# A two-layer graph network on one core: source rows recomputed from x[src], h[src] and a table of last edges, with two edge loops in place of three stages

## The chip, the cores and the metric

The kernel runs on one core of a Trainium2 chip. The metric is the device time of one execution in microseconds (us), lower is better. The engines are named as in the profile: PE (TensorE), ACT (ScalarE), DVE (VectorE), POOL (GpSimd) and SP (SyncE). PEld is the weight load of PE. Each has its own queue of instructions, and they wait for one another on semaphores.

## The reference, cut to what matters

x has N = 100000 rows of D = 128 floats. There are E = 25000 edges (src, dst), sorted by dst, so the edges of one target lie next to each other. Most nodes are the target of no edge.

```python
h = relu(layernorm(x))
# layer 0: edge MLP with batch norm, mean over the edges of a target, node MLP
he  = elu(batchnorm(concat([h[src], edge_attr]) @ W1 + b1))
agg = segment_sum(he, dst) / max(count, 1)
x   = x + elu(batchnorm(concat([h, agg]) @ W2 + b2))
# layer 1: attention over the edges of a target, 8 heads of 16
h   = relu(layernorm(x))
s   = dot(q(h)[dst], k(h)[src]) / 4          # per head
out = segment_sum(softmax_over_target(s) * v(h)[src], dst)
x   = x + out @ Wo.T + bo
```

Layer 1 needs the updated row x of both ends of each edge. Rows of targets take agg into account; a node without an incoming edge has agg = 0.

## The kernel before, in words

Nodes go through in 49 chunks of 2048 rows (NCH), edges in 50 chunks of 500 (ECH, CE), each as 4 tiles of 125 edges (TE, TP). One array in SBUF (`store`) holds 128 x 500 values per edge chunk and is rewritten from stage to stage; everything else goes through small rings of buffers. The work is a row of blocks. A block has one program per engine, and no engine begins the next block before all have ended this one, POOL and SP with them. I call them by letters here.

- **Preparation** (L212 to L346): indices, masks and weights are loaded and transposed.
- **A** (L396 to L572): layer norm and Gram matrix of the nodes, and beside it the edge MLP: POOL gathers x[src] by indirect DMAs (`fetches`, L382), each of 125 rows of 512 bytes, DVE normalises (L442, L462), ACT and PE do the rest.
- **C** (L622 to L687): ELU and a forward scan over the edges (L684). POOL gathers the first 14 chunks of x[dst] (`target_rows`, L607, its DMA L614).
- **E** (L694 to L841): the backward scan that spreads a target's mean to its edges (L744). POOL gathers the other 36 chunks of x[dst], which SP also stores to xd_d (L710).
- **F** (L868 to L926): the constants of the second batch norm. SP loads the first node rows.
- **G** (L950 to L1043): the node output for all nodes, without agg, in 196 groups of 512 rows; POOL has nothing to do. DVE per group: L975 (1.5 on average), L983, L989, L995.
- **H** (L1070 to L1212): the updated rows of the targets, x1 = x[dst] + elu(...), stored to x1_d and scattered into out (`puts`, L1056, its DMA L1065); their queries are stored to q_d.
- **K** (L1228 to L1372): POOL gathers the updated source rows from out (L391), DVE takes bo away (L1270), normalises them (L1289); PE makes keys and scores, and DVE the running maximum (L1307). Scores and maxima go to s_d and m_d.
- **I** (L1384 to L1529): weights, values, two scans (L1511, L1512), the output product, and the scatter into out (L1065).

The order within an engine is written out by hand: `pipelined` (L47) runs iteration n of a block as the list of steps in the order given, step (lag, f) on chunk n - lag. So an engine waits at the first step that is not ready, and all that stands behind it waits too. ACT loads a table of functions when it changes between square root and exponential (L181, L1102 in H).

Of the kernel before, what the change touches and what calls it, by code (L numbers as in the profile page):

```python
# [27 lines left out]
T = 16  # L28
# [57 lines left out]
def program(nc, x, src, dst, edge_attr, W1, b1, g1, be1, W2, b2, g2, be2, Wq, bq, Wk, bk, Wv, bv, Wo, bo, out):  # L86
# [5 lines left out]
    s_d = nc.dram_tensor("s_d", (ECH, 128, CE), f32, kind="Internal").ap()  # L92
    m_d = nc.dram_tensor("m_d", (ECH, 128, CE + 1), f32, kind="Internal").ap()
# [4 lines left out]
    with ctx:  # L98
# [30 lines left out]
        scai = sb("scai", [TP, NT], i32)  # L129
        tailc = sb("tailc", [TP, NT])  # L130
# [69 lines left out]
        CO, TA, NTA, INV, TCV, ZE, ON = range(7)  # L200
        row = store[0:1, PAD + 256 * 20:PAD + 256 * 20 + 512]
# [10 lines left out]
        with nc.Block() as block:  # L212
            @block.sync
            def _(sp):
# [16 lines left out]
                sp.dma_start(stay_d.rearrange("(r e) -> r e", e=ROWE), stay_b).then_inc(rows_st, 16)  # L231
                for c in range(2, 4):
                    load_nodes(sp, c, c)
                sp.wait_ge(rows_st, 80)

            @block.scalar
            def _(act):
                for w, a in ((w1a, W1[0:D, :]), (w1b, W1[D:2 * D, :]), (w2a, W2[0:D, :]), (w2b, W2[D:2 * D, :]),
                             (wraw[0], Wq), (wraw[1], Wk), (wraw[2], Wv), (wraw[3], Wo)):
                    act.dma_start(w, a).then_inc(load_w, 16)  # L240
# [5 lines left out]
            def _(pool):  # L246
                nc.gpsimd.memset(ident[:, :], 0.0)
# [15 lines left out]
            def _(dve):  # L263
# [16 lines left out]
                nc.vector.memset(zrow[:, :], 0.0)  # L280
                nc.vector.memset(ones_b[:, :], 1.0)
# [77 lines left out]
        b_load, b_attr = ([sem(f"b_{n}{k}") for k in range(4)] for n in ("load", "attr"))  # L359
# [35 lines left out]

        with nc.Block() as block:  # L396
            gx, ea = ([tiles(b) for b in buf[q:q + 4]] for q in (0, 4))
            hT, eT = ([b[:, 0:CE] for b in buf[q:q + 2]] for q in (8, 10))
# [3 lines left out]
            def _(sp):  # L402
# [10 lines left out]
                pipelined(sp, NCH, [(0, load), (2, load_attributes, ECH)])  # L413

            @block.vector
            def _(dve):
# [41 lines left out]
                def edge_normalize(c, k):  # L458
                    s = k % 2
                    dve.wait_ge(b_rs, c + 1)  # L460
                    for t in range(TE):
                        last = nc.vector.tensor_scalar(gx[k][:, t, :], gx[k][:, t, :], lnm[s][0:TP, T + t:T + t + 1],  # L462
                                                       ln[s][0:TP, RS, T + t:T + t + 1], ALU.subtract, ALU.mult)
                    last.then_inc(b_norm, 1)
# [30 lines left out]
            def _(pool):  # L495
                release(of_preparation)

                def free(c, k):
                    pool.wait_ge(b_tr, nth(c, 4))
                indexed(ECH, *fetches(pool, srci, x, gx, free, b_load))  # L500

            @block.scalar
            def _(act):
# [22 lines left out]
                def evacuate(c, k):  # L526
# [3 lines left out]
                    nc.scalar.activation(hT[s], pT[s][:, 0:CE], ACT.Relu)  # L530
# [11 lines left out]
            def _(pe):  # L542
# [13 lines left out]
                def transpose(c, k):  # L556
# [4 lines left out]
                    for src_t, to in ((gx[k], pT[s]), (ea[k], pA[s])):  # L561
# [4 lines left out]
                def project(c, k):  # L566
# [3 lines left out]
                    nc.tensor.matmul(pU[s][:, 0:CE], w1a[:, :], hT[s], start=True, stop=False)  # L570
# [18 lines left out]
        e_rows = [sem(f"e_rows{k}") for k in range(4)]  # L589
# [32 lines left out]
        with nc.Block() as block:  # L622
# [15 lines left out]
            def _(pool):  # L638
                target_rows(pool, 0, AHEAD)

# [10 lines left out]
            def _(act):  # L651
                act.sem_inc(c_exp, 4)
# [41 lines left out]
        with nc.Block() as block:  # L694
            @block.gpsimd
            def _(pool):
                release(of_scan)
                target_rows(pool, AHEAD, ECH)

            @block.sync  # L700
            def _(sp):
# [9 lines left out]
                pipelined(sp, ECH, [(0, load), (1, keep)])  # L711
# [4 lines left out]
            def _(dve):  # L716
# [43 lines left out]
                def keep_last(c, k):  # L760

                    dve.wait_ge(e_tr, c + 1)
                    nc.vector.scalar_tensor_tensor(pair[k][:, :, 128:256], pA[k % 2][0:TP, :].rearrange("p (t f) -> p t f", t=TE),
# [8 lines left out]
            def _(act):  # L772
                def normalize(c, k):
# [94 lines left out]
        with nc.Block() as block:  # L868
            @block.sync
            def _(sp):  # L870
                for m in range(SLOTS):
                    load_half(sp, m, m)

# [76 lines left out]
        with nc.Block() as block:  # L950
# [46 lines left out]

            @block.scalar
            def _(act):
                def normalize(n, k):  # L1000
# [49 lines left out]
        h_xd, h_keep, h_scat, h_qst = ([sem(f"h_{n}{k}") for k in range(4)] for n in ("xd", "keep", "scat", "qst"))  # L1050
        h_exp, h_z, h_idx, h_cut, h_sums, h_sq, h_var, h_std, h_rs = (
            sem("h_" + n) for n in ("exp", "z", "idx", "cut", "sums", "sq", "var", "std", "rs"))
        h_elu, h_tr, h_x1, h_o, h_norm, h_back, h_ht, h_q, h_put = (
            sem("h_" + n) for n in ("elu", "tr", "x1", "o", "norm", "back", "ht", "q", "put"))
# [15 lines left out]
        with nc.Block() as block:  # L1070
            xe, z, hT = ([b[:, 0:CE] for b in buf[q:q + 2]] for q in (0, 2, 4))
            hd = [tiles(b) for b in buf[6:8]]
            qo = [b[:, 0:CE] for b in buf[8:12]]
            xd, x1, ob = ([tiles(b) for b in spare[q:q + 4]] for q in (0, 4, 8))
            pX, pT, pQ = (bank[q:q + 2] for q in (0, 2, 4))

            @block.sync
            def _(sp):
                def load(c, k):
                    sp.wait_ge(h_tr, nth(c, 4))  # L1080
                    sp.dma_start(xd[k], edge_rows(xd_d, c)).then_inc(h_xd[k], 16)

                def keep_rows(c, k):
                    sp.wait_ge(h_o, nth(c))
                    sp.dma_start(edge_rows(x1_d, c), ob[k]).then_inc(h_keep[k], 16)

                def keep_queries(c, k):
                    sp.wait_ge(h_put, nth(c))
# [465 lines left out]
```

## Time and profile before

| what | value |
|---|---|
| median of 3 runs | 2288.19 us (2287.97 to 2292.19) |
| the profiled execution's own time | 2268.06 us |
| its span, first to last instruction | 2266.3 us |
| mean granted clock of TensorE | 0.866 |
| busy PE / DVE / ACT / POOL | 73% / 80% / 61% / 58% |
| DMA moved | 373.48 MB |

The span is what the profiler saw between the first and the last instruction; the profiled execution took 1.8 us more than its span and was 20.1 us below the median of the three runs. Busy shares are of the span. A stage whose engines are all far from 100% is held up by a wait or by the issue of DMAs, which is not counted as busy.

### The profile page before, as it was taken

To read this page: it belongs to the slowest core of one execution; us is meant where nothing else is said; L and a number is where in the kernel's file an instruction comes from. 1 tells how busy PE (TensorE), PEld (TensorE's weight loads), DVE (VectorE), ACT (ScalarE), POOL (GpSimd) and SP (SyncE) were. 2 spreads that over 40 slices of the span, in tenths; PEclk is the share of its full clock that TensorE was granted. 3 is DMA by queue.
4 is the path that set the end of the run, shared out by engine and by line. 5 is a ranking of instruction groups with operands and counts; after the bars stand their busy time and mean duration, and the time that the engine had idled before them with its cause. 6 is when DMAs were issued, how large, how long until landed. Compare 5 with 4: busy or idle time off the path is not lost. (4 is left out here: it accounts for less than half of the span.)

```text
span 2266.3 us, 32585 instructions
## 1 busy us (share of the span) xinstructions
PE 1665.5 (73%) x8368; PEld 1124.9 (50%) x8368; DVE 1819.9 (80%) x5917; ACT 1372.4 (61%) x2963; POOL 1312.7 (58%) x1010
## 2 busy tenths in 40 slices
PE   2888888427999899999985666643665667878872
PEld 2776776104666566666655454531222223766662
DVE  6999998897888599999986666644776777988881
ACT  3999999664666599999975666631222223333330
POOL 3666666587888100000004887878888870888887
PEclk9999999657999999999997889875767777898886
DMA  5766674025554377777753555552455556555541
GB/s 170 223 215 206 217 219 147 24 55 143 151 152 135 106 241 260 259 259 259 257 199 105 162 160 161 159 150 72 138 155 150 151 146 197 165 156 146 154 131 39
DMA packets 296173, 373.48 MB, mean 165 GB/s; under 512 B 73065, under 2 KB 249681, under 8 KB 289717
## 3 DMA queue, kind: packets, MB, share of 16 engines
q1 hardware_dynamic: 213252, 308.66, 42.5%
q0 software_dynamic: 80000, 62.14, 11.3%
q8 instruction: 71, 1.16, 0.2%
q10 hardware_dynamic: 2736, 0.60, 0.1%
q14 instruction: 114, 0.93, 0.1%
HBM read 231.98 MB, written 141.23 MB: 165 GB/s over the span
## 5 line engine op out<-in xcount | busy, mean ns | idle before, releaser
L1065 POOL DMA_INDIRECT out_rows<-xp,scai x200 | 248.5, 1242 | 527.6 <-DVE xp L1185 470.4
L1065 POOL DMA_INDIRECT out_rows<-bufs,scai x200 | 277.5, 1387 | 118.0 <-ACT bufs L1439 59.5
L391 POOL DMA_INDIRECT bufs<-in_x,srci x200 | 242.5, 1212 | 146.6 <-PE bank L563 67.4
L391 POOL DMA_INDIRECT xa<-out_rows,srci x200 | 276.2, 1381 | 66.6 <-issue 55.8
L181 ACT ACTIVATE ln<-ln,epsc 125x4 f32<-125x4 f32 (+1 forms) x202 | 56.8, 293 | 300.6 <-DVE ln L176 300.5
L552 PE MATMUL bank<-hn 128*128 128x129 f32 x1568 | 190.3, 280 | 61.3 <-ACT hn L519 58.6
L1033 PE MATMUL bank<-bufs,w2s 128*128 128x512 f32 x392 | 215.8, 632 | 18.7 <-DVE bufs L989 18.6
L552 PEld LDWEIGHTS bank<-hn 128*128 128x128 f32 x1568 | 181.0, 193 | 72.6 <-ACT hn L519 69.7
L1140 PE MATMUL bank<-ident,bufs 128*125 128x128 f32 x400 | 98.2, 334 | 122.2 <-DMA xa<-xd_d 118.6
L614 POOL DMA_INDIRECT xa<-in_x,dsti x104 | 138.6, 1332 | 54.7 <-issue 31.1
L1323 PE MATMUL bank<-ident,xa 125*128 125x125 f32 x200 | 42.5, 350 | 152.2 <-DVE xa L1289 152.2
L1140 PEld LDWEIGHTS bank<-ident,bufs 128*125 128x125 f32 x400 | 75.7, 235 | 158.5 <-issue 122.2
L1040 PEld LDWEIGHTS bank<-ident,bufs 128*128 128x128 f32 x784 | 97.7, 141 | 104.5 <-issue 101.8
L614 POOL DMA_INDIRECT hn<-in_x,dsti x96 | 127.9, 1332 | 34.2 <-issue 34.2
L989 DVE SCALAR_TENSOR_TENSOR bufs<-bank,bn,bufs 128x512 f32<-128x512 f32 x196 | 145.2, 741 | 0.1
L1016 ACT ACTIVATE bufs<-bank,bn 128x512 f32<-128x512 f32 x196 | 137.1, 699 | 1.1 <-PE bank L1033 1.0
L1439 ACT COPY bufs<-bank 125x512 f32<-125x512 f32 x50 | 29.2, 584 | 170.0 <-DMA out_rows<-bufs,scai 162.2
L516 ACT ACTIVATE hn<-xa,nmr,rstd 128x128 f32<-128x128 f32 x325 | 127.7, 480 | 6.7 <-DVE nmr L434 6.1
L516 ACT ACTIVATE hn<-xp,nmr,rstd 128x128 f32<-128x128 f32 x312 | 122.6, 480 | 4.6 <-DVE nmr L434 4.2
L1270 DVE TENSOR_TENSOR xa<-xa,bob 125x512 f32<-125x512 f32 x50 | 34.6, 693 | 110.8 <-DMA xa<-out_rows,srci 110.8
L1026 PE MATMUL bank<-ident,hn 128*128 128x128 f32 x784 | 118.9, 275 | 4.1 <-ACT hn L1004 2.2
L1011 ACT ACTIVATE bufs<-bank 128x512 f32<-128x512 f32 x196 | 119.0, 607 | 1.8 <-PE bank L1026 1.8
(250 smaller groups left out, 5050.7 us busy)
## 6 DMA issues: line engine op xcount, KB each, us to landing
xa<-in_x SPq DMA_DIRECT2D x25, 1024.0 KB
xa<-in_x SPq DMA_DIRECT2D x50, 512.0 KB, 4.4
xp<-in_x SPq DMA_DIRECT2D x24, 1024.0 KB
xp<-in_x SPq DMA_DIRECT2D x48, 512.0 KB, 4.5
out_rows<-xa SPq DMA_DIRECT2D x48, 512.0 KB, 2.9
out_rows<-xp SPq DMA_DIRECT2D x48, 512.0 KB, 2.9
m_d<-hn SPq DMA_DIRECT2D x50, 250.5 KB, 3.2
hn<-m_d SPq DMA_DIRECT2D x50, 250.5 KB, 3.2
```

What stands on the lines that cost most here:

```text
L391: nc.gpsimd.indirect_dma_start(dest[k][:, t, :], None, table[:, :], bass.IndirectOffsetOnAxis(ap=index[:, col:col + 1], axis=0)).then_inc( ...
L516: nc.scalar.activation(hn[s][:, j, 0:128], xin[k][:, j, :], ACT.Relu, scale=rstd[:, ds(c * T + j, 1)], bias=nmr[:, ds(c * T + j, 1)])
L552: last = nc.tensor.matmul(gram_h, hn[s][:, j, 0:128], hn[s][:, j, 0:129], start=False, stop=last_chunk and j == T - 1)
L614: nc.gpsimd.indirect_dma_start(gx[c % RING][:, t, :], None, x[:, :], bass.IndirectOffsetOnAxis(ap=dsti[:, col:col + 1], axis=0)).then_inc( ...
L989: nc.vector.scalar_tensor_tensor(wv[n % 4][:, :], pY[n % 3][:, :], bn[:, T2O:T2O + 1], xe[n % 4][:, :], ALU.add, ALU.max).then_inc(g_elu, 1)
L1011: nc.scalar.activation(hT[n % 4][:, :], pT[n % 2][:, :], ACT.Relu).then_inc(g_ht, 1)
L1016: nc.scalar.activation(xe[n % 4][:, :], pY[n % 3][:, :], ACT.Exp, bias=bn[:, T2:T2 + 1]).then_inc(g_exp, 1)
L1026: last = nc.tensor.transpose(pT[n % 2][:, t * 128:(t + 1) * 128], hn[n // 4 % 2][:, 4 * (n % 4) + t, 0:128], ident[:, :])
L1033: nc.tensor.matmul(pY[n % 3][:, :], w2s[:, :], hT[n % 4][:, :], start=True, stop=True).then_inc(g_y, 1)
L1040: last = nc.tensor.transpose(pO[n % 3][:, t * 128:(t + 1) * 128], wv[n % 4][:, t * 128:(t + 1) * 128], ident[:, :])
L1065: nc.gpsimd.indirect_dma_start(out[:, :], bass.IndirectOffsetOnAxis(ap=scai[:, col:col + 1], axis=0), rows[k][:, t, :], None, bounds_check ...
L1140: nc.tensor.matmul(into, z[s][:, t * TP:(t + 1) * TP], ident[:, :], start=True, stop=False)
```

## The change

Source rows are no longer gathered from out. In A, the gathered x[src] is stored to xs_d and the transposed h[src] to hs_d. In E, the mean of each target (minus one, at its last edge) is stored to agg_d, row by edge. A table last_d of N integers, filled with E in the preparation, receives the number of each target's last edge: POOL writes it with 200 scatters of 4-byte rows and reads it at src with 200 gathers (`map_units`, 4 DMAs a unit, 100 units). The units are spread: 8 in A (one after each sixth chunk of gathers), 2 at the end of POOL's part of C, 6 at the end of its part of E, 3 in F, 68 in G, 13 at the head of the new H. Stages H, K and I become two loops. The new H gathers agg_d at the looked-up rows, projects h[src] and the mean with W2, and makes the updated rows of source and target side by side, x1_d and the queries, and h of the sources in `store`. The new I does what was left of K together with I. H's 200 scatters into out are gone, and s_d and m_d too. bo is added in the output product. ACT takes the reciprocal root by Ln and Exp from one table. The table sets are loaded by hand.

```diff
+        none = bufs[0:TP, 4 * 512:4 * 512 + N // TP].bitcast(i32)
+                sp.dma_start(last_d.rearrange("(p n) o -> p (n o)", p=TP), none).then_inc(rows_st, 16)
+                nc.vector.memset(none, E)
+        M_EVERY, M_FIRST, M_SCAN, M_TARGET, M_NORM, M_NODES = 6, 8, 10, 16, 19, 87
+        def map_units(pool, first, last):
+            for u in range(first, last):
+                if u == ECH:
+                    for t in range(TE):
+                        pool.wait_ge(id_put[t], 16 * ECH)
+                for t in range(TE):
+                    col = u % ECH * TE + t
+                    if u < ECH:
+                        nc.gpsimd.indirect_dma_start(last_d[:, :], bass.IndirectOffsetOnAxis(ap=scai[:, col:col + 1], axis=0),
+                                                     edgei[:, col:col + 1], None, bounds_check=N - 1, oob_is_err=False
+                                                     ).then_inc(id_put[t], 16)
+                    else:
+                        nc.gpsimd.indirect_dma_start(lasti[:, col:col + 1], None, last_d[:, :],
+                                                     bass.IndirectOffsetOnAxis(ap=srci[:, col:col + 1], axis=0)
+                                                     ).then_inc(id_get[t], 16)
 # A, SP
+                def keep_rows(c, k):
+                    sp.wait_ge(b_load[k], loaded(c, k, TE))
+                    sp.dma_start(edge_rows(xs_d, c), gx[k]).then_inc(b_xs[k], 16)
+                def keep_features(c, k):
+                    sp.wait_ge(b_ht, nth(c))
+                    sp.dma_start(whole(hs_d, c), hT[k]).then_inc(b_hs[k], 16)
+                pipelined(sp, NCH, [(0, load), (2, load_attributes, ECH), (4, keep_rows, ECH), (8, keep_features, ECH)])
 # A, POOL: a slot is free after b_norm and b_xs, not b_tr
+                    if c % M_EVERY == M_EVERY - 1:
+                        map_units(pool, c // M_EVERY, c // M_EVERY + 1)
 # C, E, F, G, POOL
                 target_rows(pool, 0, AHEAD)
+                map_units(pool, M_FIRST, M_SCAN)
...
                 target_rows(pool, AHEAD, ECH)
+                map_units(pool, M_SCAN, M_TARGET)
...
+                map_units(pool, M_TARGET, M_NORM)
...
+                map_units(pool, M_NORM, M_NODES)
 # E, SP
+                def keep_mean(c, k):
+                    sp.wait_ge(e_agg, c + 1)
+                    sp.dma_start(edge_rows(agg_d, there(c)), pair[k][:, :, 128:256]).then_inc(e_ast[k], 16)
 # the new H
+                map_units(pool, M_NODES, UNITS)
+                for t in range(TE):
+                    pool.wait_ge(id_get[t], 16 * ECH)
+                for c in range(ECH):
+                    after(pool, h_atr, c, HF)
+                    for t in range(TE):
+                        col = c * TE + t
+                        nc.gpsimd.indirect_dma_start(ag[c % HF][:, t, :], None, agg_d[:, :],
+                                                     bass.IndirectOffsetOnAxis(ap=lasti[:, col:col + 1], axis=0)
+                                                     ).then_inc(h_ag[c % HF], 16)
+                pipelined(sp, ECH, [(0, load_features), (3, load_rows), (8, keep_rows), (12, keep_queries)])
+                pipelined(act, ECH, [(2, elu_source), (2, elu_target), (5, logs), (8, evacuate), (6, normalize_source),
+                                     (5, roots), (0, mean), (9, put)])
+                pipelined(pe, ECH, [(3, transpose), (0, mean_back), (7, back), (1, project), (8, queries)])
+                pipelined(dve, ECH, [(6, negate), (4, add_rows), (3, elu), (4, stats), (6, normalize_target), (4, add_halves),
+                                     (4, square), (4, variance)])
 # the new I
+                pipelined(sp, ECH, [(0, load), (6, load_rows)])
+                pipelined(act, ECH, [(3, exp), (5, widen), (7, put), (1, starts)])
+                pipelined(pe, ECH, [(4, denominators), (7, output), (1, scores), (1, marks), (0, keys), (2, values),
+                                    (5, replicate)])
+                pipelined(dve, ECH, [(1, times), (4, guard), (2, maximum), (6, attend), (4, invert), (2, differences),
+                                     (3, weigh), (2, cap), (3, accumulate)])
```

The steps of the new H on ACT: elu_source and elu_target are two instructions each of 500 columns with scale and bias from columns; evacuate is two, mean and put one each, of 500 columns; normalize_source is four of 128 columns; logs and roots are one each of 8 columns. On DVE: add_rows and elu are two wide ones each, stats eight of 128 columns, normalize_target four of 128, and seven small ones. On PE: mean_back is 4 transposes, transpose and back 8 each, project two products of 500 columns, queries one. In the new I, DVE has six wide instructions (times, two differences, cap, weigh, attend), three scans, and guard, invert and a copy of one column; PE has keys, scores, values and a product for bo (500 columns each), marks, 4 denominators of 8 columns, 4 transposes and 8 products of 128 columns.

## Rows read from the trace of the kernel before

**Rows 1.** The page's first line.

```profile
span 2266.3 us, 32585 instructions
```

**Rows 2.** Windows by stage; columns: stretch, us, busy us (count) of each engine, granted clock, DMA share, GB/s.

```profile
30.00:414.00 384.00, 317.79 (x2170) 257.92 (x2170) 367.83 (x1847) 360.12 (x891) 242.49 (x200) 1.00 0.64 196
...
776.00:1184.00 408.00, 383.02 (x1960) 243.22 (x1960) 399.89 (x882) 400.32 (x883) 0.00 (x0) 0.99 0.71 246
1184.00:1201.00 17.00, 0.00 (x0) 0.00 (x0) 0.00 (x0) 0.00 (x0) 0.00 (x0) 0.53 0.12 48
1201.00:1528.00 327.00, 204.18 (x1100) 161.42 (x1100) 211.27 (x900) 193.30 (x297) 248.46 (x200) 0.84 0.53 154
1528.00:1893.00 365.00, 209.96 (x450) 80.87 (x450) 247.66 (x901) 95.46 (x250) 276.17 (x200) 0.71 0.49 142
1893.00:2266.30 373.30, 272.55 (x1550) 212.18 (x1550) 284.98 (x452) 110.31 (x201) 277.48 (x200) 0.82 0.47 135
```

**Rows 3.** Groups of instructions by line, POOL, whole span.

```profile
L1065 POOL DMA_INDIRECT out_rows<-bufs,scai x200 | 277.5, 1387 | 118.0 <-ACT bufs L1439 59.5 <-issue 58.5
L391 POOL DMA_INDIRECT xa<-out_rows,srci x200 | 276.2, 1381 | 66.6 <-issue 55.8 <-PEq L1317 5.9 <-PE bank L1323 4.9
...
L391 POOL DMA_INDIRECT bufs<-in_x,srci x200 | 242.5, 1212 | 146.6 <-PE bank L563 67.4 <-issue 50.5 <-PEq L544 28.7
```

**Rows 4.** Timeline at the end of C: start us, us, engine line op.

```profile
508.07 2.63 DVE L684 TENSOR_TENSOR_SCAN store<-bank,store,bufs 128x500 f32<-128x500 f32 x2
...
514.08 1.21 POOL L614 DMA_INDIRECT hn<-in_x,dsti  x1 [0.30 <-issue]
519.18 3.94 SPq L710 DMA_DIRECT2D xd_d<-xa  x3
```

**Rows 5.** Timeline at the ends of E and F.

```profile
745.78 1.21 POOL L614 DMA_INDIRECT xa<-in_x,dsti  x1 [0.30 <-issue]
...
765.11 3.64 PE L838 MATMUL bank<-gram 125*128 125x257 f32 x16
...
769.04 1.77 SPq L866 DMA_DIRECT2D xa<-in_x  x4
...
776.11 2.03 ACT L1004 ACTIVATE hn<-xa,nmr,rstd 128x128 f32<-128x128 f32 x5 [2.99 <-PEq L868]
```

**Rows 6.** Groups by line, DVE, whole span: G's (L983, L995, L975) and one of A.

```profile
L983 DVE TENSOR_SCALAR bufs<-bufs,cols 128x512 f32<-128x512 f32 x196 | 94.0, 479 | 7.6 <-ACT bufs L1016 7.6
...
L995 DVE TENSOR_TENSOR xa<-bank,xa 128x512 f32<-128x512 f32 x100 | 68.3, 683 | 0.1
...
L975 DVE TENSOR_SCALAR hn<-xa,rstd,nmr 128x128 f32<-128x128 f32 x150 | 46.3, 338 | 0.5 <-PEq L868 0.5
...
L442 DVE TENSOR_SCALAR hn<-xa,rstd,nmr 128x128 f32<-128x128 f32 x75 | 23.7, 445 | 0.0
```

**Rows 7.** Groups by line, DVE and ACT, whole span: the kinds that the new loops use.

```profile
L1511 DVE TENSOR_TENSOR_SCAN xp<-xp,xa 128x500 f32<-128x500 f32 x50 | 62.5, 1251 | 0.0
...
L1277 DVE BATCH_NORM_STATS2 st<-xa 125x6 f32<-125x128 f32 x200 | 43.6, 281 | 0.0
...
L176 DVE SCALAR_TENSOR_TENSOR ln<-ln 125x4 f32<-125x4 f32 (+1 forms) x202 | 31.3, 155 | 0.5
...
L1102 ACT ACTIVATE bufs<-store,bn 128x500 f32<-128x500 f32 x50 | 40.1, 803 | 22.4 <-DVEq L1162 21.9
...
L531 ACT COPY bufs<-bank 128x500 f32<-128x500 f32 x50 | 27.8, 556 | 0.0
...
L779 ACT ACTIVATE gram<-xa,ln 125x128 f32<-125x128 f32 x56 | 23.1, 482 | 24.9 <-DVE ln L757 24.9
```

**Rows 8.** Timeline of PE in E at a full clock.

```profile
755.29 0.60 PE L824 MATMUL bank<-ident,bufs 128*125 128x128 f32 x4
755.73 1.00 PE L832 MATMUL bank<-bufs,w2a 128*128 128x500 f32 x2
756.57 1.00 PE L833 MATMUL bank<-bufs,w2b 128*128 128x500 f32 x2
```

More of the change, by code:

```diff
@@ new lines, in program @@
+        i_q, i_x1, i_cont, i_scat = ([sem(f"i_{n}{k}") for k in range(4)] for n in ("q", "x1", "cont", "scat"))
+        i_k, i_kq, i_s, i_mark, i_nb, i_max, i_edge, i_diff, i_cap, i_exp = (
+            sem("i_" + n) for n in ("k", "kq", "s", "mark", "nb", "max", "edge", "diff", "cap", "exp"))
+        i_v, i_w, i_sum, i_ones, i_den, i_rec, i_wide, i_rep, i_attn, i_o, i_out, i_first = (
+            sem("i_" + n) for n in ("v", "w", "sum", "ones", "den", "rec", "wide", "rep", "attn", "o", "out", "first"))
@@ L1157, in _, with keys, scores @@
-                pipelined(pe, ECH, [(1, transpose), (6, back), (8, project)])
+                def keys(c, k):
+                    after(pe, i_kq, c, 1)
+                    nc.tensor.matmul(pK[:, 0:CE], wkT[:, :], chunk(c), start=True, stop=True).then_inc(i_k, 1)
+                def scores(c, k):
+                    after(pe, i_kq, c)
+                    after(pe, i_diff, c, 2)
+                    nc.tensor.matmul(pS[c % 2][:, 0:CE], blk[:, :], kq[c % 2], start=True, stop=True).then_inc(i_s, 1)
@@ new lines, in replicate, with output @@
+                def replicate(c, k):
+                    after(pe, i_wide, c)
+                    after(pe, i_attn, c, 1)
+                    for t in range(TE):
+                        last = nc.tensor.transpose(pR[:, t * TP:(t + 1) * TP], wide[c % 2][:, t, :], ident[0:TP, 0:TP])
+                    last.then_inc(i_rep, 1)
+                def output(c, k):
+                    after(pe, i_attn, c)
+                    pe.wait_ge(i_x1[k], loaded(c, k))
+                    after(pe, i_out, c, 1)
+                    nc.tensor.matmul(pO[0:TP, :].rearrange("p (t f) -> p t f", t=TE), ones[0:1, 0:TP],
+                                     bom[0:1, :].unsqueeze(1).to_broadcast([1, TE, 128]), start=True, stop=False)
+                    for t in range(TE):
+                        into = pO[0:TP, t * 128:(t + 1) * 128]
+                        nc.tensor.matmul(into, aa[c % 2][:, t * TP:(t + 1) * TP], woT[:, :], start=False, stop=False)
+                        last = nc.tensor.matmul(into, ident[0:TP, 0:TP], x1[k][:, t, :], start=False, stop=t == TE - 1)
+                    last.then_inc(i_o, 1)
@@ L1485, in _ @@
+                nc.vector.memset(mx[3], 0.0)
                 nc.vector.memset(ll[1], 0.0)
```

668 lines of the change are left out of this document (298 added, 370 removed).

## The prediction

> **What bounds it now.** I read the page first for the span [rows 1], then the windows by stage [rows 2]. In A and G two or three engines are above 93%: DVE 367.8 of 384 us in A, DVE 399.9 and ACT 400.3 of 408 in G. In H, K and I no engine reaches 80%. What fills them is the issue of POOL's indirect DMAs: 200 of each kind [rows 3], each followed by a fixed 0.30 us marked "issue" [rows 4]. One costs 1.21 + 0.30 = 1.51 us of POOL when nothing hinders it, 1.69 in K and I, where the means are 1.381 and 1.387 against 1.212 in A [rows 3]. Four a chunk make 6.0 to 6.8 us, and 50 chunks 302 to 338 us of the 327, 365 and 373 us of H, K and I. So these three stages are bound by POOL, and the change removes one pass of 200 (H's scatter into out), replaces K's gather by one from agg_d, and folds three POOL-bound stages into two that will be bound by something else. It pays with 400 small DMAs on POOL.
>
> All sums are made against the profiled execution's own time, 2268.1 us (1.8 over its span); the median of the three runs is 20.1 us above that. I add the difference to the median.
>
> **Stages before the loops.**
> Price of a map DMA: no row shows an indirect DMA of 4-byte rows. Like those shown it has 125 rows, and POOL goes on to the next one long before the data land, so I take 1.51 us [rows 4]. Bounds: 0.30 (the issue gap alone) and 1.69 [rows 3].
> - Preparation: one more 400 KB store and one memset, +2 us (0 to 4).
> - A: 32 map DMAs are 48 us of POOL, which is busy 242.5 + 200 x 0.30 = 303 of 384 us, so they fit if the ring of four lets it run ahead. The stores of 25.6 MB add 67 GB/s to 196; G moves 246 GB/s at a DMA share of 0.71 [rows 2]. +2 us; 0 if all is covered, +20 if one wait in a few chunks is not.
> - C: DVE's last scan ends at 510.7, POOL's last gather at 515.3, and the next block starts at 519.2 [rows 4]. POOL is last already, so 8 more DMAs are 8 x 1.51 = +12 us. The 3.9 us from POOL's last DMA to the next block is the price of a block that POOL ends.
> - E: its gathers end 747.0 - 519.2 = 227.8 us after the block starts [rows 4, 5]. With 24 more (36.2) and 3.9 for the end, 267.9 against 769.0 - 519.2 = 249.9 now: +18. This also covers what the stores of agg_d may cost, up to 18 us.
> - F: 7.1 us now [rows 5]. 12 DMAs, 3.9 for the end and about 1 for the start are 23: +16.
> - G: 272 DMAs are 411 us, hidden in the 425 us of the block, the last 17 of which are an idle wait for stores [rows 2]. But DVE is full there, and it does not stay as fast: the same form of TENSOR_SCALAR takes 338 ns in G, where POOL rests, and 445 ns in A, where POOL issues (L975, L442) [rows 6]. The PSUM forms have no such row against them. So 1.5 x 0.107 for L975 and some 0.03 for L983 (512 columns, one a group; up to 0.1), 0.19 us x 196 = 37 us; less some slack, +33. Bounds: +3 (POOL's own 411 and 3.9 and a wait, against 425) and 196 x 0.3 = +59.
>
> Together +83 us. With the map DMAs at their floor C, E and F would lose 4 instead of 46.
>
> A rule bears on G. The Trainium skill, SBUF — State Buffer, "Who interferes with whom", says that a VectorE instruction in a 2-port mode and GpSimd exclude each other for a whole instruction. By it G would come out as in the third rival; L442's row, beside gathers of 1.212 us, does not agree.
>
> **The new H.** POOL begins with 13 units, 52 x 1.51 = 79 us, in which nothing else can run beyond the first loads; then some 16 us for the release, the last landing, four gathers and theirs: 95 us until the first chunk starts. Then the engines' work per chunk. Instructions that follow closely overlap by 0.07 us (L1277's 200 cover 43.6 us, 0.218 each, though each lasts 0.281) [rows 7], so I take each at its mean less 0.07.
> - ACT: 4 x 0.733 (L1102, two columns) + 4 x 0.412 (L779) + 4 x 0.486 (L531) + 0.4 for logs and roots = 6.9 us [rows 7].
> - DVE: 4 x 0.61 (L995) + 8 x 0.218 + 4 x 0.375 (L442) + 7 x 0.15 (L176) = 6.7 us [rows 6, 7].
> - PE at a full clock: 20 transposes at 0.11 and three products at 0.84 [rows 8] = 4.7 us.
> - POOL: 4 x 1.51 = 6.0 us.
>
> ACT is the longest, but one cycle is as long: ACT's evacuate comes 4.1 us into its iteration, PE then does back (0.88) and only behind it project (1.68), and ACT's next iteration starts with elu_source, which needs it: with two handovers 6.9 us. At half a clock PE's part doubles: 4.1 + 5.1 + 0.2 = 9.4 us. H, K and I now run at 0.84, 0.71 and 0.82 [rows 2], so a third of the time at the lower of 1.2 and 2.4 GHz: 0.68 x 7.0 + 0.32 x 9.4 = 7.8 us a chunk. Fill, drain over nine iterations and the last store: 25 us. So 95 + 390 + 25 = 510 us (465 to 590). Gone with the old H are its table loads.
>
> **The new I.** DVE: six wide ones at 0.61 [rows 6], three scans at 1.18 [rows 7], 0.5 for three small ones = 7.7 us. guard stands second on DVE and needs the denominators, which need the scan that has just ended: about 1.1 us of PE, of which times covers 0.6, so +0.5. PE: four products of 500 columns 3.4, marks 0.4, denominators 0.95, replicate 0.44, output 8 x 0.21 = 6.9 us. POOL: 6.0 and 3 scans that each hold it some 0.35 (two scans a chunk in I go with 4 x 0.175 us more a chunk [rows 3]) = 7.1 us. DVE leads: 8.2 us a chunk, 410 us, and 30 for fill and the last scatters: 440 us (400 to 480).
>
> **Sum.** 510 + 440 = 950 against 1065.3 us from 1201 to the end now: -115. With +83: **-32 us**. 2268.1 - 32 = 2236 for a profiled execution, 2288.2 - 32 = 2256 us on the median. Of the two loops, each 1 us a chunk more costs 50 us, so the sign turns at 0.64 us a chunk more than I have taken.
>
> **Rivals.**
> 1. *The PE-ACT cycle of the new H goes at the low clock throughout.* For: PE is busy only two thirds of the time at a full clock, and the stages where it is busy least (K) have the lowest clock. Against: at a low clock PE would be full, and the full stages run at 0.99 and 1.00 [rows 2]. Then 9.4 x 50 + 120 = 590 us, +80 to the sum: +48, 2336 us, slower. It decides from 8.5 us a chunk on. Chance 0.17, half-way values included.
> 2. *The small DMAs cost less than those shown, or hinder DVE in G less.* At the floor price 42 us go from C, E and F and 52 x 1.21 = 63 us from the start of H: -137 in all, 2151 us at the extreme, 2204 for half of it. For: 4 bytes a row instead of 512. Against: POOL's time does not wait for the landing. Chance 0.10.
> 3. *POOL ends G.* For: it has 411 of 425 us already. It decides from 1.55 us a DMA on. If a TENSOR_SCALAR shut POOL out for its whole length, G's 0.99 us of them in 2.08 would make 1.2 us of issue 2.3, and 272 x 2.6 = 707 us: +250, 2538 us. Against: in A, DVE's TENSOR_SCALARs (L442) run beside gathers whose mean is 1.212 us [rows 3], the undisturbed 1.21; there DVE is stretched instead. By that row the exclusion does not last a whole instruction for this form. A mild form, 1.6 to 1.7 us a DMA, would give +25 to +50 beyond the sum. Chance 0.05.
>
> **How the numbers follow.** The likeliest case (0.68) is the sum, 2256; its own range is 2215 to 2297, from 7.2 to 8.3 us a chunk in H, 7.8 to 8.8 in I, and G's bounds. About 0.2%, 4.6 us, is what a measurement can tell from no change. Of the 0.68, 0.58 are faster by more, 0.05 within, 0.05 slower. Rival 2 adds 0.10 faster; of rival 1, 0.01 is no change and 0.16 slower; rival 3 adds 0.05 slower. Faster 0.68, same 0.06, slower 0.26. The range reaches to half of rival 2 and half of rival 1: 2190 to 2315.
>
> **What would show it.** In the changed profile: gathers or scatters of last_d near 1.2 us with 0.30 behind each; C, E and F each ended by POOL, 12, 18 and 16 us later; L975's successor at 0.44 us in G, and G 30 us longer; an idle start of about 95 us in the new H; then 7.8 us a chunk in H with ACT as the fullest engine and its waits on PE's project, and 8.2 in I with DVE above 90%. The forecast is wrong if the loops take more than 8.5 us a chunk, if G is longer by 70 us or more, or if the small DMAs are much cheaper.

## The result, and the profile after

The changed kernel takes 2536.85 us (median of 4 runs, 2534.38 to 2541.92), the kernel before on the same chip 2288.84 us (2287.97 to 2292.19): a ratio of 1.108, 95% interval 1.106 to 1.111. It is slower by 11%; the forecast was 2256 us, in a range up to 2315. The profiled execution took 2535.3 us, 299 us more than the 2236 us forecast for it.

The windows by stage of the kernel after, in its order (preparation, A, C, E, F, G, new H, new I), answer to [rows 2]. Columns: window, its length, busy time of PE, PEld, DVE, ACT and POOL with the count of instructions, granted clock, DMA share, GB/s. The lines of preparation, C and F are left out (...).

```profile
...
34.60:525.90 491.30, 369.91 (x2170) 305.76 (x2170) 364.97 (x1847) 359.10 (x890) 281.31 (x232) 0.88 0.69 203
...
642.40:969.60 327.20, 259.71 (x1054) 167.02 (x1054) 199.57 (x754) 149.75 (x351) 205.45 (x168) 0.93 0.54 144
...
990.20:1442.20 452.00, 388.93 (x1960) 245.19 (x1960) 409.84 (x882) 401.47 (x883) 344.92 (x272) 0.96 0.81 220
1442.20:2062.20 620.00, 313.31 (x1300) 205.18 (x1300) 293.90 (x1150) 331.94 (x700) 310.74 (x252) 0.79 0.54 125
2062.20:2533.50 471.30, 428.30 (x1850) 262.64 (x1850) 380.97 (x603) 139.96 (x250) 265.58 (x200) 0.85 0.30 80
```

The last column of the table below is what the sum missed by. Forecasts are the prediction's terms added to the stage before. A stage lasts from the end of the block before it to its own end.

| stage | before | forecast | after | missed by |
|---|---|---|---|---|
| preparation | 30.0 | 32 | 34.6 | +2.6 |
| A | 384.1 | 386 | 491.3 | +105 |
| C | 105.1 | 117 | 116.5 | -1 |
| E | 249.9 | 268 | 327.2 | +59 |
| F | 7.1 | 23 | 20.6 | -2 |
| G | 425.0 | 458 | 452.0 | -6 |
| H, K, I; new H and I | 1065.3 | 510 + 440 | 620.0 + 471.3 | +110, +31 |

Three stages hold 274 of the 299 us: A, E and the new H. In none of them is an engine full: in the new H the fullest, ACT, has 332 of 620 us. DMA does not look full either, at a share of 0.54 in E and in H, where G runs at 0.81. The waits lead to transfers all the same. Three of the chief ones of the new H: engine and line that wait, what they waited for, us in total, times, the longest.

```profile
DVE ln L1332 <- ACT ln L1232: 188.1, 47, 13.8
ACT bufs L1258 <- DMA q_d<-bufs: 160.6, 42, 20.8
PE bank L1300 <- ACT bufs L1258: 152.9, 45, 18.3
```

L1258 is ACT's `put`, which waits until one of its two buffers is stored. It is the last step of ACT's list, so ACT's next steps, roots (L1232) among them, stand behind it, and with them DVE and PE. In A, DVE waits 108 us in 44 waits for the node rows (L472).

And the issue of a store, a third of a microsecond elsewhere on SP, takes microseconds. SP's instructions of L1195 (x1 to device memory) and L774 (agg_d), by source line; duration in ns, least, median, longest:

```profile
L1195 SPq DMA_DIRECT2D x_d<-xp x50: 327/3364/7306, 1577.3 to 2047.7; - x50
L774 SPq DMA_DIRECT2D agg_d<-gram x26: 1845/2524/4052, 660.4 to 961.5; - x26
```

The stretch that shows what is full stands at the end of E, where POOL and the other transfers have stopped and SP stores agg_d and nothing else, back to back. DMA view, 950 to 960 us: tenths of the 16 engines busy in 40 slices, and the totals.

```profile
DMA  3333333333333333333333333333363333333333
DMA packets 2141, 1.10 MB, mean 110 GB/s; under 512 B 20, under 2 KB 2140, under 8 KB 2140
```

The queue always has a next store waiting, and yet a third of the engines work, without a break: 5 of 16 is 0.31. The window's mean share is 0.36. The records of the packets, sorted by how many are under way at once:

```
after, 950 to 960 us, 2120 packets of 512 B, 27.0 ns each
packets at once:   5        6        7        any other
us:                4.68     3.36     1.93     0.03
```

Their starts give the number itself. In ns after 950 us the first are 3, 10, 12, 14, 15, then 27, 34, 35, 37, 39, then 50, 57, 59, 61, 62: five streams, each with a packet every 23.6 ns over the 10 us. A packet's record lasts 27.0 ns, so the records of one stream overlap a little, which makes 6 and 7 at once and 0.36 out of five.

SP issues them without a pause. Start, time taken in us, and how many:

```profile
949.69 4.64 SPq L774 DMA_DIRECT2D agg_d<-gram  x2
954.37 4.80 SPq L774 DMA_DIRECT2D agg_d<-bufs  x2
```

Each of these stores has 125 partitions, and 125 has the divisors 5, 25 and 125. That gave theory 2: a transfer of 125 partitions goes over 5 of the 16 engines, which then are full. Theory 1 came first: SP's queue works off its transfers one behind the other, each by its number of rows.

### The profile page after: what moved, and what is told of

Read it like the earlier page. It is cut to its first block and busy times, and to the rows that moved or that the text cites. A ratio compares the mean times of both kernels' runs of the same rounds, so it can differ in the third digit from the quotient of the medians.

```text
span 2533.5 us, 32283 instructions
## 1 busy us (share of the span) xinstructions
PE 1796.4 (71%) x8418; PEld 1197.6 (47%) x8418; DVE 1757.6 (69%) x5418; ACT 1451.2 (57%) x3165; POOL 1517.3 (60%) x1211
## 5 line engine op out<-in xcount | busy, mean ns | idle before, releaser
L1149 POOL DMA_INDIRECT out_rows<-bufs,scai x200 | 265.6, 1328 | 274.0 <-ACT bufs L1413 221.9
L1175 POOL DMA_INDIRECT xa<-agg_d,lasti x200 | 247.9, 1239 | 218.7 <-PE bank L1268 166.3
L423 POOL DMA_INDIRECT last_d<-edgei,scai x200 | 242.5, 1213 | 146.9 <-issue 142.7
L609 PE MATMUL bank<-hn 128*128 128x129 f32 x1568 | 239.4, 324 | 108.9 <-ACT hn L574 108.7
L427 POOL DMA_INDIRECT lasti<-last_d,srci x200 | 257.3, 1286 | 72.6 <-issue 64.4
L609 PEld LDWEIGHTS bank<-hn 128*128 128x128 f32 x1568 | 230.1, 237 | 120.1 <-ACT hn L574 119.8
L1300 PE MATMUL bank<-bufs,wqT 128*128 128x500 f32 x100 | 71.8, 808 | 152.9 <-ACT bufs L1258 152.9
L1332 DVE SCALAR_TENSOR_TENSOR ln<-lnm,ln 125x8 f32<-125x8 f32 x50 | 8.4, 167 | 188.1 <-ACT ln L1232 188.1
L1258 ACT ACTIVATE bufs<-bank,cols 128x500 f32<-128x500 f32 x50 | 33.8, 677 | 162.2 <-DMA q_d<-bufs 160.6
L472 DVE BATCH_NORM_STATS2 st<-xa 128x6 f32<-128x128 f32 x400 | 79.7, 277 | 61.2 <-DMA xa<-in_x 53.7
```

Source lines behind the costliest of these rows:

```text
L423: nc.gpsimd.indirect_dma_start(last_d[:, :], bass.IndirectOffsetOnAxis(ap=scai[:, col:col + 1], axis=0), edgei[:, col:col + 1], None, boun ...
L427: nc.gpsimd.indirect_dma_start(lasti[:, col:col + 1], None, last_d[:, :], bass.IndirectOffsetOnAxis(ap=srci[:, col:col + 1], axis=0)).then ...
L609: last = nc.tensor.matmul(gram_h, hn[s][:, j, 0:128], hn[s][:, j, 0:129], start=False, stop=last_chunk and j == T - 1)
L1149: nc.gpsimd.indirect_dma_start(out[:, :], bass.IndirectOffsetOnAxis(ap=scai[:, col:col + 1], axis=0), rows[k][:, t, :], None, bounds_check ...
L1175: nc.gpsimd.indirect_dma_start(ag[c % HF][:, t, :], None, agg_d[:, :], bass.IndirectOffsetOnAxis(ap=lasti[:, col:col + 1], axis=0)).then_i ...
```

## The experiments

Blocks are separated by barriers, so one kernel can test several stages. "Before" on the chips used took 2279 to 2285 us. The diffs below show the lines that matter; the expectation ahead of each says what else goes with them. Three kernels leave out part of the computation: e1_few_stores, e9_less_pe and e10_less_dve. All times by stage, in us:

| run | A | E | G | H | I | all |
|---|---|---|---|---|---|---|
| after | 491.3 | 327.2 | 452.0 | 620.0 | 471.3 | 2535.3 |
| e5_after_again | 483.5 | 337.5 | 440.1 | 622.1 | 471.7 | 2528.2 |
| e1_few_stores | 414.0 | 328.8 | 439.3 | 571.3 | 467.5 | 2394.8 |
| e2_wide_rows | 471.6 | 327.0 | 439.4 | 573.1 | 467.6 | 2451.9 |
| e3_act_queue | 473.5 | 319.8 | 440.5 | 601.8 | 467.9 | 2477.1 |
| e4_ring_of_four | 485.4 | 336.2 | 424.4 | 1023.2 | 467.9 | 2911.0 |
| e6_pad_narrow | 424.6 | 268.2 | 446.0 | 532.7 | 472.0 | 2317.0 |
| e7_pad_wide | 434.1 | 268.0 | 441.3 | 511.1 | 469.0 | 2296.8 |
| e8_attr_split | 391.2 | 268.2 | 441.8 | 512.9 | 467.7 | 2255.7 |
| e9_less_pe | 386.7 | 268.3 | 440.7 | 511.5 | 456.4 | 2237.2 |
| e10_less_dve | 387.1 | 268.0 | 440.3 | 505.0 | 443.1 | 2217.4 |
| e11_spread_guard | 400.5 | 268.5 | 452.6 | 487.6 | 425.8 | 2197.2 |

"All" is the profiled execution's own time, one execution for each row. C was 116.4 or 116.5 in all of them. The first two rows are one kernel on two chips, and with the stages that a run left as they were they show the scatter: A 483.5 to 491.3, E 327.2 to 337.5, G 439.3 to 452.0, I 467.5 to 471.7; H, at 512.9 in e8_attr_split, was 511.5 and 505.0 in the next two runs, on another chip and with no edit to it.

### Fewer stores

> Leaves out part of the computation: A stores x[src] for the chunks 0 to 5 only and the features for chunk 0 only; the new H loads the features of chunk 0 each time and x[src] only six times. Theory 1 (SP's hardware queue works off its transfers one behind the other, and one of 500 rows of 512 bytes takes it about 2.4 us): A falls from 491 to 385-400 us, the new H loses one 500-row transfer of about 2.4 us a chunk and goes from 10.2 to about 7.8 us a chunk, 620 to some 500-515 us. Rival a (A is longer because of its 32 map DMAs on POOL, or of a slower DVE): A stays above 470. Rival b (the new H is held by the cycle of PE and ACT at a low clock, as in the first rival of the prediction): H stays at 10 us a chunk, 610-620 us.

```diff
-                    sp.wait_ge(b_ht, nth(c))
-                    sp.dma_start(whole(hs_d, c), hT[k]).then_inc(b_hs[k], 16)
+                    if c == 0:
+                        sp.wait_ge(b_ht, nth(c))
+                        sp.dma_start(whole(hs_d, c), hT[k]).then_inc(b_hs[k], 16)
```

A 414, H 571. The stores are most of A's loss, not the map DMAs, and H goes with its transfers, so both rivals fall. But both stages stayed longer than theory 1 allowed, by 14 and 56 us.

### Longer rows

> The rows of x[src], x[dst] and x1 lie in device memory as 125 rows of 2 KB a chunk in place of 500 of 512 bytes; the same bytes on the same queues. Theory 1, in the form that the queue's time goes by the number of rows: A from 9.9 to about 8.4 us a chunk (491 to some 415 us), E some 1.5 us a chunk less (327 to 260-290), the new H three transfers shorter by some 1.5 us each: 620 to 500-530 us with the engines as the bound, and the new I's load of x1 costs less without moving its time. Rival (the bytes, or the 16 DMA engines' busy time, are what counts): all stages within 2% of what they were, above all A 480 or more and H 600 or more.

```diff
-    xd_d = nc.dram_tensor("xd_d", (E, D), f32, kind="Internal").ap()
+    xd_d = nc.dram_tensor("xd_d", (ECH, TP, TE * D), f32, kind="Internal").ap()
```

A quarter of the rows, and A came down by 20 us, E by nothing, H by 47. Theory 1 fails, by 57 us in A and 37 in E. The rival fails in H, and by 8 us in A. Five engines would explain H: three transfers of 125 x 93.6 ns / 5 = 2.34 us and two of 128 x 115 ns / 16 = 0.92 make 8.9 us a chunk, with the prediction's 120 us for start and end 565 us. The same sum would take some 0.6 us a chunk off E, where nothing moved, so this run alone decides nothing about E.

### The other queue

> The stores of x[src] and of the features in A, of the mean in E, and of x1 and the queries in the new H are issued by ACT and not by SP; sizes, bytes and rows are the same. Theory 1 (it is the one queue that is full, not the DMA engines): A falls from 491 to 390-420 us, E from 327 to 265-285, the new H from 620 to 490-530, each with ACT's issue time beside it. Rival (the 16 DMA engines or the memory are full): A stays above 470, E above 310, H above 600, whichever engine issues.

```diff
-                pipelined(sp, ECH, [(0, load), (1, keep), (7, keep_mean)])
+                pipelined(sp, ECH, [(0, load), (1, keep)])
```

(keep_mean then stands last in ACT's list, and so on in A and H.) A 473.5, E 319.8, H 601.8: theory 1 falls. A second queue takes 7 to 20 us off a stage, so it isn't the queue that is full. All three stages lie where the rival, 16 full engines, had them, but the share in E is 0.53, so all 16 aren't full either. What is full is the same for both queues. The Trainium skill, DMA: Bandwidth & Descriptors, "Issuing engines are not separate DMA queues", holds that transfers of SP and ACT share the same engines; by this run that is so.

### A ring of four, and G without map DMAs

> The ring of the queries' buffers has four in place of two, and G issues no map DMAs: all 81 units that are then left stand at the head of the new H. If the wait of ACT for a stored buffer is what costs H its time: 10.2 to 8 us a chunk. Theory 1: ACT's wait goes away, but a chunk stays at 9.5-10.2 us, since the queue still has the same transfers to work off. G: by the prediction's term (DVE stretched by POOL's DMAs, 0.19 us x 196) it returns from 452 to 420-430 us and the line that was L975 to about 340 ns; if the stores or the state of the chip made it longer, it stays above 445. The start of H becomes longer by 68 units x 4 x 1.51 = 411 us, if the small DMAs cost 1.51 us each there too.

```diff
-        M_EVERY, M_FIRST, M_SCAN, M_TARGET, M_NORM, M_NODES = 6, 8, 10, 16, 19, 87
+        M_EVERY, M_FIRST, M_SCAN, M_TARGET, M_NORM, M_NODES = 6, 8, 10, 16, 19, 19
```

The small DMAs at the head of H start 1.49 us (scatters) and 1.51 us (gathers) apart here too, so 272 more make the start 411 us longer. H less that is 612: ACT's wait for a buffer, 160 us in the profile, was worth at most 10 us. It was where the delay showed and not what made it. The wait for a stored buffer is gone, and another transfer, the load of x[dst], has taken its place:

```profile
DVE xp L1317 <- DMA xp<-xd_d: 179.9, 43, 6.1
```

G is at 424.4, as before the change.

### The control

> The changed kernel once more, as the control for the runs beside it: 2515-2545 us; A 485-495, E 320-330, the new H 610-620 and the new I 465-472 us, and G within 439-453, which tells whether G's 452 us against the 439 us of three edited kernels that leave G as it is was a matter of the chip.

The total, G and I lie in the expected ranges; E is 7.5 us over it, H 2 over and A 1.5 under. G took 440.1 us on this chip and 452.0 in the first profile.

### 128 partitions in place of 125

> The scratch arrays of x[src], x[dst], x1 and of the means are padded to 128 partitions a chunk, so that each of these DMAs moves 128 partitions and not 125; the rows stay 512 bytes long, 512 of them a DMA. Theory 2 (a DMA of 125 partitions is spread over 5 of the 16 DMA engines, which then work off 100 rows each; on the first five engines a chunk of the new H needs 3 x 500 x 27 ns / 5 = 8.1 us and some 2.2 us of the rest, 10.3 in all; one of 128 partitions is spread over 16): A falls from 491 to 390-405 us, E from 327 to 262-275, where POOL ends it, the new H from 620 to 500-530. Theory 1 (time by the number of rows in a queue): nothing changes, 512 rows in place of 500: A above 480, E above 320, H above 600. Rival (bytes): nothing changes either.

```diff
-                    sp.dma_start(edge_rows(xs_d, c), gx[k]).then_inc(b_xs[k], 16)
+                    sp.dma_start(chunk_rows(xs_d, c), full(buf[k])).then_inc(b_xs[k], 16)
+        def chunk_rows(a, c):
+            return a[ds(c * (128 * TE), 128 * TE), :].rearrange("(t p) f -> p t f", t=TE)
```

(chunk_rows is a new function; full is the buffer with all 128 partitions; the numbers in last_d become rows of the padded agg_d.) More bytes and more rows, and 211 us less than the control: E 268.2, where POOL ends it, H 532.7 (3 us over the range), A 424.6 (20 over; why stands at e8_attr_split). Theory 1 and the rival by bytes, which both had no change, are ruled out.

> As the run before, but with the four rows of a partition side by side, so that each DMA is 128 rows of 2 KB. Theory 2: about the same as with 512-byte rows, within 10 us a stage, since 512 x 27 ns and 128 x 84 ns on 16 engines are 0.9 and 0.7 us a DMA: A 388-403, E 262-275, H 500-530 us, in all 2310-2370 us. If both the number of engines and the length of the rows counted fully, this kernel would be shorter than the narrow one by over 30 us.

```diff
-            return a[ds(c * (128 * TE), 128 * TE), :].rearrange("(t p) f -> p t f", t=TE)
+            return a[ds(c * (128 * TE), 128 * TE), :].rearrange("(p t) f -> p t f", t=TE)
```

E 268.0, H 511.1. The length of the rows counted for 22 us in H and for nothing in E; in A it went 10 us the other way, to 434.1, 31 over the range. The total, 2296.8, is 13 under its range, and the 20 us less are under the 30 us at which rows would have counted fully. (agg_d's pieces stay at 512 bytes, as they are taken out of rows of 258 floats.) The same two lines of SP as above:

```profile
L1208 SPq DMA_DIRECT2D x_d<-xp x50: 420/432/2659, 1444.4 to 1809.2; - x50
L787 SPq DMA_DIRECT2D agg_d<-gram x26: 513/525/737, 600.4 to 826.1; - x26
```

3364 ns became 432, and 2524 became 525. Where four stores of agg_d follow one another in E, 817.5 to 822 us, the DMA view of this run shows the engines at nine tenths for most of the time, not three:

```profile
DMA  9999999795996499999999999999996499999972
DMA packets 2164, 1.03 MB, mean 230 GB/s; under 512 B 156, under 2 KB 2164, under 8 KB 2164
```

2048 packets in 4.7 us are 1.2 us a store, against 2120 in 10.0 us, 2.4 a store, with packets of the same 512 bytes. That is twice as fast and not 16/5 = 3.2 times: the records last 34 ns here, and the view has gaps, at tenths of 4 to 6. What limits the four stores then is not shown.

### The load of edge_attr

> The kernel before this one, and the load of edge_attr in A (125 partitions, which the kernel before the change has too) cut into one of 120 and one of 5 partitions. Theory 2: 120 partitions go over more engines than 5, so the first five engines lose another 500 x 27 ns / 5 = 2.7 us a chunk less 0.9; A is then held by its engines and stays at 384-395 us, some 5-10 us shorter than in the run before. Rival (A is held by DVE beside POOL's map DMAs): A as in the run before within 3 us.

```diff
-                    sp.dma_start(ea[k], edge_rows(edge_attr, c)).then_inc(b_attr[k], 16)
+                    rows = edge_rows(edge_attr, c)
+                    sp.dma_start(ea[k][0:120], rows[0:120]).then_inc(b_attr[k], 16)
+                    sp.dma_start(ea[k][120:125], rows[120:125]).then_inc(b_attr[k], 16)
```

A fell by 43 us to 391.2. That is in the expected range; the fall of 5 to 10 us was worked out from a run before that should have been at 388 to 403 and was at 434.1. There A was still held by this one DMA, and the store of x[src] behind it on SP took 5.7 us to issue (L463). Here it takes 0.35 (L465):

```profile
L463 SPq DMA_DIRECT2D xs_d<-bufs x50: 319/5702/8304, 49.0 to 452.1; - x50
L465 SPq DMA_DIRECT2D xs_d<-bufs x50: 320/350/1588, 49.9 to 404.0; - x50
```

Two of its stages, in windows: A and H.

```profile
34.81:426.00 391.19, 323.54 (x2170) 264.03 (x2170) 363.92 (x1847) 358.56 (x890) 281.30 (x232) 0.98 0.94 256
...
1273.35:1786.26 512.91, 289.85 (x1300) 179.40 (x1300) 293.60 (x1150) 332.13 (x700) 312.15 (x252) 0.83 0.71 153
```

A moves 256 GB/s in place of 203, at a share of 0.94 in place of 0.69. 2255.7 us is 24 us under the kernel before on the same chip (2279.3), where the prediction had set the changed kernel 32 us under it, with this cure that it did not know to be needed. Part of that is luck: G is 16 us shorter than its term and I 28 us longer.

### What holds the new I

> The kernel with the split load, and in the new I the product that adds the bias and the four that add x1 are left out (the output lacks both); DVE's work is the same. Theory P (the new I is held by PE, whose products take half again to twice as long in the stretches at the low clock): the left-out 0.84 us and 4 x 0.06-0.2 at a full clock, more at a low one, come off each chunk: I from 468 to 380-415 us. Theory D (as the prediction had it: DVE leads, with its wait in guard for the denominators): I stays at 455-470 us, or falls only by the few us that guard waits less. Other stages unchanged within 1%.

```diff
-                        nc.tensor.matmul(into, aa[c % 2][:, t * TP:(t + 1) * TP], woT[:, :], start=False, stop=False)
-                        last = nc.tensor.matmul(into, ident[0:TP, 0:TP], x1[k][:, t, :], start=False, stop=t == TE - 1)
+                        last = nc.tensor.matmul(into, aa[c % 2][:, t * TP:(t + 1) * TP], woT[:, :], start=True, stop=True)
```

(The product that adds the bias, five lines further up, is left out too.) I 456.4: PE's busy time fell from 422 to 351 us and the stage by 11, where theory P wanted 53 or more. The granted clock fell with it, from 0.86 to 0.81:

```profile
1779.00:2235.43 456.43, 351.18 (x1350) 204.64 (x1350) 379.69 (x603) 143.77 (x250) 282.00 (x200) 0.81 0.31 83
```

> The kernel with the split load, and in the new I cap works on one column in place of 500 (the cap at segment starts is left out): 0.5 us of DVE less a chunk, PE as it was. Theory D: I from 468 to 440-447 us. Theory P: I stays at 460-470 us. If both this run and the one before shorten I, the two engines are in one cycle.

```diff
-                    nc.vector.tensor_tensor(dd[k], dd[k], nb[c % 2], ALU.min).then_inc(i_cap, 1)
+                    nc.vector.tensor_tensor(dd[k][:, 0:1], dd[k][:, 0:1], nb[c % 2][:, 0:1], ALU.min).then_inc(i_cap, 1)
```

I 443.1: 25 us less in DVE's work, 25 us less in the stage. So DVE leads, and by the 11 us of the run before, which is more than I's scatter of 4 us, PE is bound to it.

> The whole computation again. In the new I guard stands behind maximum on DVE, so that the denominators have 1.8 us more: Theory D: I loses guard's wait, 47 us in all, and falls to 425-445; Theory P: 455-470. And POOL's map units are laid out otherwise: 12 in A, 2 in C, 6 in E, none in F, 70 in G, 10 at the head of the new H. F back at 7 us, H 513 less 3 x 6.04 = 495, C and E as they were (116, 268), G 440-450 (POOL then has 423 of them), A 391-400. In all 2190-2235 us on a chip where the kernel before takes 2280-2288: faster by 2 to 4%.

```diff
-                pipelined(dve, ECH, [(1, times), (4, guard), (2, maximum), (6, attend), (4, invert), (2, differences),
+                pipelined(dve, ECH, [(1, times), (2, maximum), (4, guard), (6, attend), (4, invert), (2, differences),
-        M_EVERY, M_FIRST, M_SCAN, M_TARGET, M_NORM, M_NODES = 6, 8, 10, 16, 19, 87
+        M_EVERY, M_FIRST, M_SCAN, M_TARGET, M_NORM, M_NODES = 4, 12, 14, 20, 20, 90
```

Median of 4 runs 2198.3 us, of the kernel before beside it 2280.6 (7 runs): a ratio of 0.965, 0.960 to 0.970. This version beats the kernel before and the changed one. I is at 425.8, 42 us less. In e8_attr_split, with the old order, guard's wait stood in the waits of I as

```profile
DVE gram L1533 <- PE bank L1456: 46.6, 50, 3.1
```

and in this run as

```profile
DVE gram L1533 <- PE bank L1456: 3.1, 2, 1.9
```

F is at 8.1 and H at 487.6, 7 us under the expected, which is no more than H's scatter. A is at the upper end of its range and G 3 us over it. Against e8_attr_split the stages differ by -42 in I, -25 in H, -13 in F, +9 in A and +11 in G. G became 11 us longer, 452.6: POOL has 280 DMAs there and ends it, its last one 450.4 us after the start, while DVE ends at 418.9. Against DVE's end and the 17 us of stores behind it, 14 us or two units too many had been put there.

### The same cure in the kernel before

> The kernel before the change, with the same cure: x[dst] and x1 lie in device memory as 128 partitions of 2 KB a chunk, and the load of edge_attr in A is cut into 120 and 5 partitions. Theory 2 together with the profile of before (E, H, K and I are held by POOL's indirect DMAs, A and G by DVE and ACT): the first five engines had room to spare there, so the time moves by less than 1%: A 375-384 us, E 248-250, H 325-328, K 365, I 370-373, in all 0 to 12 us less. If the three stages were held by their transfers too, this kernel would be faster by over 30 us, and the comparison of the two kernels with the cure in both would be another.

```diff
-                    sp.dma_start(edge_rows(xd_d, there(c)), gx[c % RING]).then_inc(e_xd[c % RING], 16)
+                    sp.dma_start(chunk_rows(xd_d, there(c)), full(ringb[c % RING])).then_inc(e_xd[c % RING], 16)
```

Median 2261.0 us against 2280.8, ratio 0.992 (0.989 to 0.995). A 379.6, E 250.3, G 425.0, H 324.5, K 360.3, I 377.5. The medians differ by 20 us where 0 to 12 were expected, and K is 5 us under and I 4 us over what was expected; why is open. Of the stages whose transfers were padded or cut, A is 4 us shorter than before, H 3 us, E is the same and I 4 us longer. So five engines cost the kernel before about 1% at most, and the changed one 272 us of 2528 (e5 to e8). With the cure in both, the two kernels are about equal: 0.992 here, and 0.990 for e8_attr_split in one run against one. The rest of the 0.965 comes from the order in I and the spread of the units.

## Why the prediction was wrong

**The step that failed** is the pricing of transfers. For A it set the 67 GB/s of the new stores beside the 246 GB/s that G moves at a DMA share of 0.71, hence +2 us and at most +20; for E it let the 18 us of POOL's DMAs cover the stores of agg_d too; for the new H it had no term of transfers at all. It took the 16 engines as one pool and looked at bytes. In this kernel a transfer of 125 partitions runs on five. A grew by 107 us, E by 77, and the new H took 620 us and not 510; with these transfers on more engines they are at 391.2, 268.2 and 512.9. Per chunk, from the packet times in the traces, rows on five engines and rows on sixteen:

- A: (500 + 500) x 29.7 ns / 5 = 5.9, nodes 128 x 398 / 16 = 3.2, features 128 x 93 / 16 = 0.7: 9.9 us, measured 9.8 a chunk. Before: 3.1 + 3.0 = 6.1, under the 7.5 us that DVE was busy (367.8 / 49).
- E: 1000 x 29.0 / 5 = 5.8 and 128 x 117 / 16 = 0.9: 6.7 us, measured 6.9 while POOL issues, 5.5 after it. Before: 2.9 + 0.9 = 3.9, under the 4.75 us at which the chunks followed one another.
- New H: 1500 x 28.2 / 5 = 8.5 and 256 x 107 / 16 = 1.7: 10.2 us, measured 10.3. The engines need 7.8 by the prediction.

Measured is the time from one chunk's store to the next, in the middle of the stage. Two things are left out that roughly cancel: POOL's own packets, 1.1 to 2.2 us a chunk if they spread over 16 engines, and the overlap of records, by which five engines do 500 rows in 2.36 us and not in 2.7. With both in, the sums are 9.8, 6.8 and 11.0 us, and 5.7 at E's end, so they are good to a tenth and no better. The packet sizes are those of the trace: 512 B for a row, 8192 B for a partition of nodes, 2000 B for one of features. That the five engines are the same each time is not seen directly, as the records do not name the engine; it is inferred from the three sums and from e3, where two queues together gained little.

The Trainium skill has the rule, in DMA: Bandwidth & Descriptors, "Why a DMA increments its semaphore by 16 and not by 1": a DMA goes over the largest number of engines up to 16 that divides the slowest dimension of both sides. For 125 that is 5, for 128 it is 16, and for 120 it is 15. The five streams and the nine tenths of the two DMA views agree; the 15 no view here isolates.

The trace of before already held a sign. Of H it shows SP's issue of the x1 store (L1085):

```profile
L1085 SPq DMA_DIRECT2D x_d<-xp x50: 252/2606/3376, 1213.0 to 1504.1; - x50
```

2.6 us for an issue that costs 0.3 elsewhere on the same queue: H had 1000 rows on five engines, 1000 x 27.8 ns / 5 = 5.6 us, and 0.7 for the queries, 6.3 us, where 327 / 50 is 6.5 a chunk and POOL's four DMAs are 6.0. By this sum H stood near both bounds; freed of this one it gained 2.6 us (e12). The prediction asked what SP's transfers add in bytes and never what an issue on SP costs.

**New I, +31.** DVE leads at 7.6 us busy a chunk, as forecast (7.7). The wait in guard was 0.95 us (47.3 in 50), not 0.5; it makes 22 of the 31. What remains, 9 us, may be fill and end; it was not tested. Moving guard gave back 42.

**G, -6, but by another road.** The prediction had DVE end G, stretched by 37 us. In the profile after, the successors of L983 and L975 in [rows 6]:

```profile
L1057 DVE TENSOR_SCALAR bufs<-bufs,cols 128x512 f32<-128x512 f32 x196 | 103.5, 528 | 7.1 <-ACT bufs L1096 7.1
...
L1049 DVE TENSOR_SCALAR hn<-xa,rstd,nmr 128x128 f32<-128x128 f32 x150 | 53.2, 394 | 20.5 <-PEq L938 12.9 <-DMA xa<-in_x 7.4
```

L1049 is at 394 ns and not 445; without map DMAs (e4) it is 332 and L1057 is 473. DVE's last instruction ends 430.7 us after the start, 23 later than before: 13 are waits for node rows, and DVE's busy time grew by 10 (409.8 against 399.9), so that term was 27 us too large; POOL's last ends 450.2 after it. POOL ends G in every run that has the units there: 272 DMAs at 1.65 us each here, 1.61 in the control (440.1), not 1.51. The 148 gathers of the map:

```profile
L427 POOL DMA_INDIRECT lasti<-last_d,srci x148 | 194.4, 1313 | 53.5 <-issue 45.3 <-DMA last_d<-edgei,scai 8.2
```

So the third rival's mechanism holds in its mild form, at the lower end of its 1.6 to 1.7 us. Its prices do not: both forms add to a sum that already has G's 33 us in it, so the strong form comes to 2505 and not 2538 us, and 1.65 us a DMA ends G near the 458 of the sum and not 25 beyond it. That 2538 met the measured time is chance: G is 27 us longer and not 282.

**What held.** C +11.4 for +12 and F +13.6 for +16: a DMA of 4-byte rows costs POOL 1.21 + 0.30 us like one of 512-byte rows, so the first half of rival 2 falls. Its second half, that they hinder DVE in G less, came true, but POOL ended the stage. POOL ended C 3.2 us after its last DMA, F 2.1 and G 1.8, where the prediction took 3.9. The start of the new H: first product at 91 us, 95 forecast. With the cure, E is at 268.2 (forecast 268), H at 512.9 (510), at a granted clock of 0.83, and rival 1, H at the low clock throughout, falls; A is 391 (386).

## What to carry to other kernels

Before adding a transfer, ask over how many DMA engines it goes, and sum the load of the fullest engine, not the mean share: a share of 0.3 that never moved while a queue was full was 5 of 16 here. Pad a scratch array of one's own to 128 partitions, even if more bytes move; cut an input of 125 into 120 and 5. And where an engine waits longest for a buffer's store, a deeper ring gains nothing if the transfers themselves are the bound.

## What the runs showed of the hardware

- 125 partitions: 2.4 us for 250 KB with nothing beside it, five streams of packets, 110 GB/s in the view. 128 partitions: 1.2 us for 256 KB, packets of 512 B in both.
- Full DMA engines showed as long issue instructions on SP (a median of 3.4 us in place of 0.4 for x1, 2.5 in place of 0.5 for agg_d), beside the waits of other engines.
- Moving stores from SP's queue to ACT's took 7 to 20 us off a stage of 320 to 620.
- With less work for PE in the same stage the granted clock fell from 0.86 to 0.81 (e8 to e9). What that cost the stage is not shown.
